# Second feed-forward of a ViT tower: the load of a chunk is issued one chunk sooner, in front of the store of the chunk three places back

## The chip, the cores and the metric

The kernel runs on one core of a Trainium2 chip. The metric is the time of the whole program on the device, in microseconds (us), lower is better. A run gives one number; the profile is of one further execution of the same program.

## The reference, cut to what matters

The model is a small vision transformer: patch embedding, attention, a feed-forward with four experts, a second attention, and a second feed-forward, each followed by a residual sum and a layer norm. The change is in the last stage alone, which computes this for 64 x 197 tokens of 192 features:

```
orig_out = gelu(x @ w1 + b1) @ w2 + b2                 # 192 -> 768 -> 192
gate_probs = softmax(xf @ router_w + router_b)         # 3 experts
topk_probs, topk_idx = top_k(gate_probs, 2)            # the two best, renormed
down = einsum('td,edr->ter', xf, w_down)               # rank 8 for each expert
up = einsum('ter,erd->ted', gelu(down), w_up)
moe_out = einsum('ted,te->td', up, comb_w)
h = layernorm(h + orig_out + moe_out)
```

## The kernel before

The tower runs as six phases, one behind the other; each writes its tokens to HBM and the next reads them. The last is `ffn` (line 830). It works on NC = 33 chunks of 384 tokens (3 tiles of 128 partitions, CT = 3). There is no scheduler: the order on each engine is the order in which the code is written. `run_steps` (line 57) calls a `body(t, i, front, core, tail)` for every chunk t on every engine, with two chunks for one turn of a hardware loop; i and j are the two buffers, j that of the chunks t - 1 and t + 1. "Body t" below is that call for chunk t.

What each engine does in body t:

- SyncE (SP, which issues the transfers): waits until the residual of chunk t - 1 is made, and issues the load of chunk t + 1 from HBM (`h`) into `f_xtok` (line 934); then waits until chunk t - 1 is normed, and issues its store to `out` (line 943).
- GpSimd (POOL): splits chunk t + 1 in two halves of fp16: `f_settle` (line 1188, one element, the first behind the wait for the load), the cast to the high half (1189) and the subtraction that gives the low half `f_xsp` (1191). Then the router's power `f_ex` (1208), `f_rstd` of chunk t - 1 (1211), and the residual `f_xres` of chunk t + 1 (1195), the last reader of its `f_xtok`.
- TensorE (PE): six steps n = 0 to 5. In each, the up product `f_U` of step n (lines 960 and 962) and the down product `f_Y` of two steps back (975 to 977). In step 3 the transposes of chunk t + 1 (line 987, `f_X`), which wait for `f_xsp`. In step 5, last in the body, the transposes of the routed low-rank part (line 1006, `f_G`), which wait for `f_lowc`.
- ScalarE (ACT): gelu `f_hid` (1040), its fp16 high half `f_hh` (1044) in each step; behind step 3's also the copies of the transposes to `f_xs` (1028, 1031).
- VectorE (DVE): in each step `f_hl` (1131) = `f_hid` - `f_hh`, for which the down product waits. In step 0 the router's choice, in step 1 the sum `f_acc` of chunk t - 1, in step 2 its statistics, in step 3 `f_kept`, `f_share`, `f_den` (1096 to 1104), in step 4 `f_comb`, `f_lowf`, `f_lowc` high and low (1109, 1111, 1118, 1121), in step 5 the normed `f_h` of chunk t - 1 (1145).

"hl of step 4" is the `f_hl` that VectorE makes in step 4, and so on.

Of the kernel before, what the change touches and what calls it, by code (L numbers as in the profile page):

```python
# [34 lines left out]
def wait(eng, semaphore, value):  # L35

    if isinstance(value, int) and value <= 0:
        return
    eng.wait_ge(semaphore, value)
# [17 lines left out]
def run_steps(eng, n, body):  # L57


    body(-1, 1, True, False, False)  # L60
    body(0, 0, n > 1, True, False)
    pairs = max(0, (n - 2) // 2)
    if pairs:
        with eng.Fori(0, pairs) as pair:
            body(pair * 2 + 1, 1, True, True, True)
            body(pair * 2 + 2, 0, True, True, True)
    for t in range(2 * pairs + 1, n + 1):
        body(t, t % 2, t + 1 < n, t < n, True)


def setup(nc, loads_all, consts_d, masks, ident, ident16, sem, sb, sums, scratch, fill_d, tokens):
# [758 lines left out]
def ffn(nc, NC, src_d, dst_d, W, ident16, sem, sb, pb):  # L830
# [68 lines left out]
    xres_ready = sem(n_("xres_ready"))  # L899
# [12 lines left out]
    def tok_view(d, t):  # L912
        s = slice(t * CHUNK, t * CHUNK + CHUNK) if isinstance(t, int) else bass.ds(t * CHUNK, CHUNK)
        return d[s, :].rearrange("(c p) f -> p c f", c=CT)

    def run(eng, body):

        def shifted(t, i, front, core, tail):
            if not isinstance(t, int) or t >= 0:
                body(t, i, front, core, tail)  # L920
        run_steps(eng, NC, shifted)
# [7 lines left out]
    with nc.Block() as block:  # L929

        @block.sync
        def _(sp):
            def load(t, i):
                sp.dma_start(xtok[i][:, :, :], tok_view(src_d, t)).then_inc(loaded[i], 16)  # L934

            def body(t, i, front, core, tail):
                j = 1 - i
                if front:
                    wait(sp, xres_ready, t)
                    load(t + 1, j)  # L940
                if tail:
                    sp.wait_ge(h_ready, CT * t)
                    sp.dma_start(tok_view(dst_d, t - 1), hout[j][:, :, :]).then_inc(stored[j], 16)  # L943

            load(0, 0)
            run(sp, body)
            for i in range(2):
                sp.wait_ge(stored[i], 16 * ((NC + 1 - i) // 2))

# [482 lines left out]
def expert_ffn(nc, NC, NB, src_d, dst_d, place_d, places, W, table, ident, sem, sb, pb):  # L1432
# [58 lines left out]
    def run(eng, body):  # L1491
        run_steps(eng, NC, body)
# [405 lines left out]
```

## Time and profile before

| | |
|---|---|
| median of 3 runs | 3482.71 us (3482.55 to 3487.35) |
| profiled execution | 3481.77 us |
| its span, first to last instruction | 3480.0 us |
| mean granted TensorE clock of the span | 0.933 |
| busy in the whole span: PE, DVE, ACT, POOL | 3027.6, 2419.6, 2165.3, 1762.7 us |
| last phase, first load issued to end | 3027.7 to 3480.0 us |
| of 100 us there, 3200 to 3300: PE, DVE, ACT, POOL busy | 83.9, 64.1, 63.0, 50.4 us |
| granted clock in that stretch | 1.00 |

A time is read as start and duration from the start of the span. The last phase is 13% of the span. TensorE is its busiest engine, with some 16 of 100 us idle.

### The profile page before, as it was taken

The page shows a single profiled execution, that of the slowest core. Times are in us where ns is not written, and L with a number is a line of the kernel's source. Part 1 is how long each engine was busy: PE and PEld are TensorE (multiplying, and loading weights), DVE is VectorE, ACT ScalarE, POOL GpSimd, SP SyncE. Part 2 cuts the span into 40 slices and gives each one's busy share as a digit, 9 for nine tenths or more (in the row PEclk, how much of TensorE's full clock was granted, in tenths as well). Part 3 has the DMA queues.
Part 4 walks back from the last instruction along what each step waited for, and adds up shares of the span by engine and source line. Part 5 has one row for each costly group of instructions (what it writes and reads, how often), then busy time and mean ns, then how long its engine had stood idle before and what let it go on. Part 6 is the DMA issues. An engine that isn't in the chain of part 4 may idle for free. (4 is left out here: it accounts for less than half of the span.)

```text
span 3480.0 us, 117897 instructions
## 1 busy us (share of the span) xinstructions
PE 3027.6 (87%) x42770; PEld 2283.9 (66%) x42771; DVE 2419.6 (70%) x5797; ACT 2165.3 (62%) x3872; POOL 1762.7 (51%) x2405
## 2 busy tenths in 40 slices
PE   3999999999996969999588888888888888688887
PEld 2777777777775947777366666666666666466666
DVE  3777777777773446666477777777777777466666
ACT  3777777777763246666266666666666666566665
POOL 1666666666665722222355555555555555445454
PEclk9999999999995579999699999999999999899999
DMA  5111111111113632222000000000000000011111
GB/s 184 41 48 52 49 47 52 49 47 52 51 32 102 189 89 70 71 71 69 17 19 16 20 16 16 16 20 16 16 16 20 17 16 17 23 41 41 47 41 44
DMA packets 168169, 162.15 MB, mean 47 GB/s; under 512 B 57422, under 2 KB 152497, under 8 KB 167441
## 3 DMA queue, kind: packets, MB, share of 16 engines
q1 hardware_dynamic: 140174, 129.41, 12.6%
q0 software_dynamic: 14992, 25.98, 2.4%
q10 hardware_dynamic: 12915, 5.56, 0.6%
q8 instruction: 59, 0.97, 0.1%
q14 instruction: 29, 0.24, 0.0%
HBM read 101.78 MB, written 59.13 MB: 46 GB/s over the span
## 5 line engine op out<-in xcount | busy, mean ns | idle before, releaser
L684 DVE TENSOR_REDUCE a_nmax<-a_F 69x2 f16<-69x786 f32 (+3 forms) x1152 | 1104.5, 979 | 353.0 <-PE a_F L487 201.3
L588 ACT ACTIVATE a_p<-a_S 128x788 f32<-128x788 f32 (+2 forms) x1152 | 884.8, 821 | 243.6 <-PE a_S L443 235.9
L397 PE MATMUL a_F<-a_xs,sb_attn_hi 128*128 128x197 f16 x2313 | 420.9, 266 | 12.0 <-DVE a_nmax L684 5.0
L748 POOL TENSOR_TENSOR a_settle<-a_settle 1x1 f32<-1x1 f32 x577 | 105.5, 183 | 637.2 <-DVE a_otok L698 255.0
L458 PE MATMUL a_F<-a_p,a_v 128*32 128x197 f32 (+1 forms) x6144 | 359.7, 350 | 0.2 <-DVE a_xtok L651 0.2
L397 PE MATMUL a_F<-a_xs,sb_attn_lo 128*128 128x197 f16 x1542 | 355.0, 265 | 0.0
L487 PE MATMUL a_F<-a_kq 32*128 32x197 f16 (+1 forms) x1536 | 210.7, 269 | 92.8 <-DVE a_nmax L684 62.0
L397 PEld LDWEIGHTS a_F<-a_xs,sb_attn_hi 128*128 128x128 f16 x2313 | 234.5, 103 | 67.2 <-issue 30.2
L821 POOL TENSOR_SCALAR a_h<-a_r,a_mv,a_rstd 128x192 f32<-128x192 f32 (+1 forms) x256 | 266.5, 1042 | 0.1
L809 POOL TENSOR_TENSOR a_xres<-a_xtok,sb_bo 128x384 f32<-128x384 f32 x128 | 128.4, 1003 | 246.5 <-DVE a_r L705 246.5
L487 PEld LDWEIGHTS a_F<-a_kq 32*128 32x128 f16 (+1 forms) x1536 | 82.1, 99 | 254.3 <-DVE a_nmax L684 134.2
L506 PE MATMUL a_F<-sb_wtok_hi,a_ph 128*69 128x192 f16 (+1 forms) x768 | 192.8, 251 | 60.0 <-POOL a_pl L784 48.5
L567 ACT ACTIVATE a_kq<-a_F,sb_masks 128x394 f16<-128x394 f32 (+1 forms) x128 | 64.8, 506 | 278.3 <-PE a_F L397 278.3
L458 PEld LDWEIGHTS a_F<-a_p,a_v 128*32 128x32 f32 (+1 forms) x6144 | 171.1, 114 | 98.2 <-issue 24.3
L443 PE MATMUL a_S<-a_kq 32*128 32x197 f16 (+1 forms) x6144 | 227.3, 254 | 2.9 <-ACT a_p L588 2.8
L1635 DVE TENSOR_TENSOR x_hl<-x_hid,x_hh 128x384 f16<-128x384 f32 x216 | 122.4, 567 | 134.4 <-ACT x_hh L1599 130.5
L1131 DVE TENSOR_TENSOR f_hl<-f_hid,f_hh 128x384 f16<-128x384 f32 x198 | 119.6, 604 | 118.9 <-ACT f_hh L1044 115.4
L487 PE MATMUL a_F<-a_kqs,a_kq 32*128 32x196 f16 (+1 forms) x1536 | 200.2, 255 | 0.0
L1696 POOL TENSOR_TENSOR x_rstd<-x_ve,x_mhalf 128x3 f32<-128x3 f32 x36 | 40.3, 1120 | 304.0 <-DVE x_ve L1664 304.0
L1595 ACT ACTIVATE x_hid<-x_U,sb_b 128x384 f32<-128x384 f32 x216 | 125.6, 581 | 106.2 <-PE x_U L1528 94.7
L506 PE MATMUL a_F<-sb_wtok_hi,a_pl 128*69 128x192 f16 (+1 forms) x768 | 190.8, 248 | 0.0
L506 PE MATMUL a_F<-sb_wtok_lo,a_ph 128*69 128x192 f16 (+1 forms) x768 | 190.7, 248 | 0.0
(245 smaller groups left out, 8718.4 us busy)
## 6 DMA issues: line engine op xcount, KB each, us to landing
a_patch<-xp SPq DMA_DIRECT2D x64, 591.0 KB, 3.8
x_xtok<-grouped SPq DMA_DIRECT2D x36, 384.0 KB, 3.3
h<-a_h SPq DMA_DIRECT2D x128, 96.0 KB
grouped<-x_h SPq DMA_DIRECT2D x36, 288.0 KB, 2.3
rt_xtok<-h SPq DMA_DIRECT2D x33, 288.0 KB, 3.1
f_xtok<-h SPq DMA_DIRECT2D x33, 288.0 KB, 3.0
out<-f_h SPq DMA_DIRECT2D x33, 288.0 KB, 2.4
h<-a_h SPq DMA_DIRECT2D x128, 51.8 KB
```

The lines of the kernel that those rows point to most:

```text
L397: ins = nc.tensor.matmul(out, l, rr, start=n == 0, stop=n == len(pairs) - 1, skip_group_check=True)
L443: ins = nc.tensor.matmul(S[0:m, h, kt * NT:kt * NT + NT], ks, part(kq[k], queries, heads_of(h), g, 0, NT), start=kt == 0 and keys == K1, s ...
L458: ins = nc.tensor.matmul(out[32 * h:32 * h + 32, 0:NT], v[0:m, kt, HG * g + h, :], probs[(k * U + g * BG + b) % SETS][kt][0:m, h, :], star ...
L487: ins = nc.tensor.matmul(out[:, hh, 0:NT] if own else out[:, hh, NT:NKEYS], part(kq[k], Q1, heads_of(h), which, t0, m), keys(h, which) if ...
L506: ins = nc.tensor.matmul(out[0:m, 0:E], x[:, kk, t0:t0 + m], w[:, kk, :], start=kk == 0 and third == 0, stop=kk == KD - 1 and third == 2)
L588: ins = nc.scalar.activation(probs[(k * U + idx) % SETS][kt][0:m, :, :], S[0:m, :, kt * NT:kt * NT + NT], ACT.Exp, scale=scale)
L684: ins = nc.vector.tensor_reduce(out=dst, in_=src, op=ALU.max, axis=AX.X, negate=True)
L809: ins = pool.tensor_tensor(xres[k][:, :, :], xtok[k][:, :, 0:E], W["bo"][:, :].unsqueeze(1).broadcast_to([P, 2, E]), ALU.add)
L821: ins = pool.tensor_scalar(hout[k][0:m, tt, :], r[0:m, tt, :], mv[0:m, tt, 0:1], rstd[0:m, tt:tt + 1], ALU.subtract, ALU.mult)
L1131: nc.vector.tensor_tensor(hl[n % 3][:, :], hid[n % 2][:, :], hh[n % 3][:, :], ALU.subtract).then_inc(hl_ready, 1)
L1595: nc.scalar.activation(hid[n % 2][:, :], U[n % 2][:, :], ACT.Gelu, bias=W["b1"][:, bass.ds(e * KD + n, 1)]).then_inc(gelu_done, 1)
L1635: nc.vector.tensor_tensor(hl[n % 3][:, :], hid[n % 2][:, :], hh[n % 3][:, :], ALU.subtract).then_inc(hl_ready, 1)
```

## The change

On SyncE the issue of loads is a chunk further ahead. Before, body t issued the load of chunk t + 1 and then the store of chunk t - 1. Now body t issues the load of chunk t + 2, into the buffer of chunk t, and then the same store. It waits until the residual of chunk t itself is made, the last reader of that buffer. Two loads (chunks 0 and 1) go out ahead of the bodies.

```
+def run_loads(eng, n, body):
+    body(0, 0, n > 2, False)
+    pairs = max(0, (n - 3) // 2)
+    if pairs:
+        with eng.Fori(0, pairs) as pair:
+            body(pair * 2 + 1, 1, True, True)
+            body(pair * 2 + 2, 0, True, True)
+    for t in range(2 * pairs + 1, n + 1):
+        body(t, t % 2, t + 2 < n, True)
...
-            def body(t, i, front, core, tail):
+            def body(t, i, front, tail):
                 j = 1 - i
                 if front:
-                    wait(sp, xres_ready, t)
-                    load(t + 1, j)
+                    sp.wait_ge(xres_ready, t + 1)
+                    load(t + 2, i)
                 if tail:
                     sp.wait_ge(h_ready, CT * t)
                     sp.dma_start(tok_view(dst_d, t - 1), hout[j][:, :, :]).then_inc(stored[j], 16)
 
             load(0, 0)
-            run(sp, body)
+            load(1, 1)
+            run_loads(sp, NC, body)
```

SyncE's queue in the last phase before, from its first load to the end of its loop. `f1_xtok0` and `f1_xtok1` are the two buffers of the loads, `h2` the tokens in HBM, `f1_h0` and `f1_h1` the two buffers of the stores; the rows of line 64 are the loop's head and back edge.

```order
L934 DMA f1_xtok0<-h2 128x3x192
L934 DMA f1_xtok1<-h2 128x3x192
L64 UNCONDITIONAL_BRANCH
L64 ISA
L934 ISA
L934 DMA f1_xtok0<-h2 128x3x192
L942 REGISTER_ALU
L943 ISA
L943 DMA out<-f1_h0 128x3x192
L934 ISA
L934 DMA f1_xtok1<-h2 128x3x192
```

The same stretch of the same queue now:

```order
L947 DMA f1_xtok0<-h2 128x3x192
L947 DMA f1_xtok1<-h2 128x3x192
L947 DMA f1_xtok0<-h2 128x3x192
L77 UNCONDITIONAL_BRANCH
L77 ISA
L947 ISA
L947 DMA f1_xtok1<-h2 128x3x192
L955 ISA
L956 ISA
L956 DMA out<-f1_h0 128x3x192
L947 ISA
L947 DMA f1_xtok0<-h2 128x3x192
```

Three loads stand ahead of the loop where two stood, and the first load in the loop is that of chunk 3 where it was that of chunk 2. The last body in the queue has a store alone where it had a load and a store; the number of loads and stores is the same. On PE, ACT, DVE and POOL the order of instructions is the same in both kernels, row for row, but for the line numbers.

## Rows read from the trace of the kernel before

**Rows 1.** Waits from 3100 to 3400 us: who waited for whom, total, times, longest.

```profile
POOL f_settle L1188 <- DMA f_xtok<-h: 154.8, 23, 7.0
PE f_X L987 <- POOL f_xsp L1191: 22.9, 22, 1.1
```

**Rows 2.** Timeline of PE, two chunks: start, duration, instruction, idle before and its releaser.

```profile
3205.72 0.37 PE L1006 MATMUL f_G<-sb_ident,f_lowc 128*96 128x128 f16 x3 [0.69 <-DVE f_lowc L1121]
3206.33 0.66 PE L960 MATMUL f_U<-f_xs,sb_w_hi 128*128 128x384 f16 x3 [0.25 <-issue]
...
3214.09 0.67 PE L987 MATMUL f_X<-sb_ident,f_xsp 128*128 128x128 f16 x9 [1.09 <-POOL f_xsp L1191]
...
3219.30 0.37 PE L1006 MATMUL f_G<-sb_ident,f_lowc 128*96 128x128 f16 x3 [0.68 <-DVE f_lowc L1121]
3219.50 0.65 PE L960 MATMUL f_U<-f_xs,sb_w_hi 128*128 128x384 f16 x3
```

**Rows 3.** Timeline of PE, start of the phase and the last of its loop.

```profile
3046.93 0.37 PE L1006 MATMUL f_G<-sb_ident,f_lowc 128*96 128x128 f16 x3 [1.01 <-DVE f_lowc L1121]
3047.25 0.66 PE L960 MATMUL f_U<-f_xs,sb_w_hi 128*128 128x384 f16 x3
...
3053.76 0.67 PE L987 MATMUL f_X<-sb_ident,f_xsp 128*128 128x128 f16 x9
...
3058.91 0.37 PE L1006 MATMUL f_G<-sb_ident,f_lowc 128*96 128x128 f16 x3 [0.64 <-DVE f_lowc L1121]
...
3459.63 0.37 PE L1006 MATMUL f_G<-sb_ident,f_lowc 128*96 128x128 f16 x3 [0.76 <-DVE f_lowc L1121]
```

**Rows 4.** A load's issue in SP's timeline; all loads in the page's DMA issues.

```profile
3208.11 0.38 SPq L934 DMA_DIRECT2D f_xtok<-h  x1
...
f_xtok<-h SPq DMA_DIRECT2D x33, 288.0 KB, 3.0
```

**Rows 5.** Timelines of DVE and POOL, the chunk of rows 2; POOL in chunk 1.

```profile
3212.27 0.56 DVE L1131 TENSOR_TENSOR f_hl<-f_hid,f_hh 128x384 f16<-128x384 f32 x1 [0.66 <-ACT f_hh L1044]
...
3212.34 1.63 POOL L1191 TENSOR_TENSOR f_xsp<-f_xtok,f_xsp 128x576 f16<-128x576 f32 x1
...
3055.99 1.41 POOL L1195 TENSOR_TENSOR f_xres<-f_xtok,sb_b 128x576 f32<-128x576 f32 x1
```

**Rows 6.** Timeline of DVE, step 4 of chunk 1.

```profile
3057.39 0.56 DVE L1131 TENSOR_TENSOR f_hl<-f_hid,f_hh 128x384 f16<-128x384 f32 x1 [0.93 <-ACT f_hh L1044]
...
3058.07 0.23 DVE L1111 TENSOR_TENSOR f_lowf<-f_low,f_comb 128x72 f32<-128x72 f32 x1
3058.34 0.26 DVE L1118 CAST f_lowc<-f_lowf 128x144 f16<-128x144 f32 x1
3058.63 0.23 DVE L1121 TENSOR_TENSOR f_lowc<-f_lowf,f_lowc 128x72 f16<-128x72 f32 x1
```

**Rows 7.** Timelines of DVE and POOL in chunk 0, where both work on SBUF at once.

```profile
3043.46 0.75 DVE L1096 SCALAR_TENSOR_TENSOR f_kept<-f_dropped,f_ex 128x9 f32<-128x9 f32 x1
3043.53 0.65 POOL L1189 CAST f_xsp<-f_xtok 128x576 f16<-128x576 f32 x1
3044.24 0.17 DVE L1099 SCALAR_TENSOR_TENSOR f_share<-f_ex,f_kept 128x9 f32<-128x9 f32 x1
3044.26 1.30 POOL L1191 TENSOR_TENSOR f_xsp<-f_xtok,f_xsp 128x576 f16<-128x576 f32 x1
```

**Rows 8.** Timelines of DVE and POOL, two chunks where the POOL cast meets hl.

```profile
3157.65 0.18 POOL L1188 TENSOR_TENSOR f_settle<-f_settle 1x1 f32<-1x1 f32 x1 [6.68 <-DMA f_xtok<-h]
3157.67 0.58 DVE L1131 TENSOR_TENSOR f_hl<-f_hid,f_hh 128x384 f16<-128x384 f32 x1
3157.78 0.99 POOL L1189 CAST f_xsp<-f_xtok 128x576 f16<-128x576 f32 x1
...
3344.85 1.13 DVE L1131 TENSOR_TENSOR f_hl<-f_hid,f_hh 128x384 f16<-128x384 f32 x1
3344.91 0.65 POOL L1189 CAST f_xsp<-f_xtok 128x576 f16<-128x576 f32 x1
```

## The prediction, made before the changed kernel had run

> **What bounds it now.** I read the waits of the last phase first. POOL waits for the load of a chunk, 154.8 us in 23 times, 6.7 each, and PE waits for POOL's split of it, 22.9 us in 22 times [rows 1]. Only the second is on the engine that is busiest. PE's timeline shows it: 1.09 us idle ahead of the transposes of every chunk [rows 2]. It also shows a second wait, 0.68 us ahead of `f_G`, for VectorE's `f_lowc`. These two are the places where PE's order is held, and I count a chunk from the first up product, U: U to transposes, transposes to `f_G`, `f_G` to the next U.
>
> In a steady chunk these are 3206.33 to 3214.09 = 7.76, 3214.09 to 3219.30 = 5.21, and 0.20 or, over the loop's back edge, 3206.33 - 3205.72 = 0.61 [rows 2]; 13.37 with the mean of the last two, 0.405.
>
> The phase itself holds the picture of a chunk without the first wait. Chunk 2 was loaded early, at the start of the phase, so in chunk 1 the transposes wait for nothing: U to transposes 3053.76 - 3047.25 = 6.51, transposes to `f_G` 5.15, together 11.66 [rows 3].
>
> Why is PE's wait 1.09 and so even? The split's subtraction starts 0.07 behind hl of step 2 and takes 1.63, and ends 1.14 after hl's end (3213.97 against 3212.83) [rows 5]. It begins to work when hl is done. VectorE and GpSimd exclude each other here, and this decides the case. Other rows say it from the other side: `f_kept`, nine elements, takes 0.75 under the POOL cast and ends 0.03 after it; an hl takes 1.13 instead of 0.56 when it meets the POOL cast and ends 0.42 after it (3345.98 against 3345.56) [rows 5, 7, 8]. An op that is held does its whole data part afterwards.
>
> **The change, part by part.**
>
> The issue. The load of chunk t + 2 now goes where the load of chunk t + 1 went, about 1.8 us after U (3208.11 - 3206.33), and lands 3.0 later [rows 2, 4]. It is wanted in the next body or late in this one, over 5 us after landing. POOL's wait goes to nothing. Nothing is added on SyncE: as many loads and stores, and no load waits behind anything that it did not wait behind before; the residual for which it now waits is ready in the chunk before. Cost nothing, and if the load were late by its whole latency, 3.0, it would still have cover.
>
> The gain. POOL no longer idles, and the split of a chunk runs right behind the residual before it, some 9 us ahead of its transposes. PE's 1.09 goes. Count from the first `f_G` to the last one of a loaded chunk, 3046.93 to 3459.63: 412.70 us in 31 chunks [rows 3]. Undisturbed, 31 x 11.66 + 31 x 0.405 = 374.0. The whole gain is 38.7 us, 1.29 for each of the 30 chunks that wait today.
>
> What takes its place. The split moves to a new place on VectorE's clock. The residual of chunk 1 ends at 3055.99 + 1.41 = 3057.40, and hl of step 4 starts at 3057.39 [rows 5, 6]. So from now on `f_settle`, the cast (0.65) and the subtraction (1.14 from where it may begin, and a lead of 0.13, as the cast's 0.65 has when it ends 0.52 behind an hl [rows 5, 8]) stand right over hl of step 4, `f_comb`, `f_lowf`, and the two `f_lowc`, the very chain for which PE waits at `f_G` [rows 2, 6]. Behind U, undisturbed, this chain is: hl 10.14 to 10.70, the low half of `f_lowc` ends 11.61, `f_G` 11.66.
>
> With the split over it, when hl is first and the cast second:
> - hl ends 10.70. The cast is held until then and ends 0.52 later, 11.22 (3158.77 against 3158.25 in [rows 8]).
> - `f_comb` stands behind hl as `f_kept` did and ends 0.03 after the cast, 11.25.
> - `f_lowf` starts 0.03 later, 11.28, and ends 11.51. The subtraction starts beside it, as in rows 7 beside `f_share`, and ends 1.14 after it, 12.65.
> - The cast to `f_lowc` starts 11.55. Whether it is held is not shown by any row. It has one input, but does 144 elements in 0.26 where 72 of two inputs take 0.23 [rows 6]: two elements at a time, so it may use what POOL uses. Held, it ends about 0.12 behind the subtraction, 12.77; the low half, 0.03 + 0.23 later, 13.03; `f_G` 13.09, which is 1.43 late.
> - Not held, only the low half is: it ends 12.74, `f_G` 12.79, 1.13 late.
>
> The Trainium skill, "SBUF — State Buffer", section "SBUF: two separate sides", calls this an exclusive lock: whichever of a VectorE op with two SBUF inputs and a GpSimd op starts first has the shared pair for its whole instruction, and the other fully blocks. By that rule the trace agrees (0.75 for nine elements), and it speaks against this change; by the opposite, a sharing of bandwidth, the sum would be close to the whole gain.
>
> **The sum.** 30 chunks x 1.43 = 42.9 late against 38.7 gained: +4.2 us. I take the held cast, since its row reads as two elements at a time. On the profiled execution, 3481.77, this is 3486.0; its median of runs is 0.94 higher, so 3487 for the median. The bounds of the sum: 30 x 1.13 gives -4.8, and the next paragraph's 30 x 1.67 gives +11.4.
>
> **The rivals.**
>
> *The cast goes first (slower).* `f_settle` begins with the end of the residual, and the cast about 0.09 behind the start of hl, by the 0.18 that `f_settle` takes and the 0.05 by which the cast overlaps its end. When the cast started 0.11 behind hl, hl was first and took 0.58; when it started 0.06 behind, the cast was first and hl took 1.13 [rows 8]. Mine is between the two. If the cast is first it ends at 10.88, hl 0.42 later at 11.30; the subtraction, pending, follows at once and ends 12.43; `f_comb` 12.46; the rest of the chain is 0.82 (0.03 ahead of 3058.07 to 3058.86, [rows 6]), 13.28; `f_G` 13.33, 1.67 late. 30 x 1.67 - 38.7 = +11.4: 3494.1. The point from which it decides is a start distance between 0.06 and 0.11.
>
> *The low cast isn't held (a little faster).* -4.8: 3477.9. Against it is its 0.26.
>
> *The gain comes through (faster).* If POOL's split lies elsewhere than I place it, for instance because the loop's back edge delays it by more than half a microsecond on GpSimd as it costs 0.4 on PE, or if small ops slip through, then half or all of 38.7 stays: 3463 to 3444. Against it: POOL has the 1.4 us residual to hide a back edge, and `f_kept` was held.
>
> *The transfer isn't what POOL waits for, and nothing changes.* The load lands 3.0 after its issue and the split follows; I give this 0.02.
>
> **Chances.** A measurement of this kernel can tell about 0.2%, 7 us. Forecast (hl first, low cast held) 0.36; low cast not held 0.14; the cast first 0.36; much of the gain stays 0.12; no effect 0.02. Faster by over 0.2%: 0.13, the fourth with a little of the second. Slower: 0.39, the third with a few of the first. Within: 0.48. The range leaves out the fourth case and takes in the others with the spread of runs: 3475 to 3497.
>
> **What would show it.** In the trace after, POOL's wait for the load should be gone and PE should go into the transposes without idle time, 6.5 behind U. hl of step 4 should take 0.56 (in the slower rival 1.1), `f_comb` over 0.6 instead of under 0.2, the subtraction some 1.35, the cast to `f_lowc` some 1.2 or, if it isn't held, 0.26 with the low half near 0.9. PE's wait ahead of `f_G` should be near 2.1 instead of 0.68, and a chunk 13.2 to 13.8. `f_kept`'s wait for `f_ex` should be gone, since the power no longer stands behind the split. I would be wrong if the POOL instructions don't follow each other from the residual on, or if VectorE's ops of step 4 keep their durations.

## The result, and the profile after

The changed kernel takes 3511.87 us (median of 4 runs, 3508.64 to 3515.04), the kernel before 3484.55 beside it (3482.55 to 3487.35). The ratio is 1.0075, interval 1.0061 to 1.0089: slower by 0.75%. The profiled execution took 3510.69 us against 3481.77, 28.9 more; its span is 3508.9.

Lines that the change moved have other numbers now: 960 is 974, 987 is 1001, 1006 is 1020 on PE; on VectorE and GpSimd each is 14 higher (`f_hl` 1145, `f_comb` 1123, the cast of the split 1203).

The waits of the last phase from 3100 to 3400 us, in the same view as [rows 1]:

```profile
POOL f_ex L1222 <- DVE f_eq L1097: 106.4, 21, 5.9
...
PE f_G L1020 <- DVE f_lowc L1135: 48.7, 21, 2.3
```

The two waits of [rows 1] are gone: nobody waits for the load in this stretch, and PE does not wait for the split. In their place is one of 2.3 us a chunk ahead of `f_G`, which was 0.68 [rows 2].

PE's timeline, two chunks, as in [rows 2]: `f_G` ends a chunk, `f_U` opens it, `f_X` are the transposes.

```profile
3213.50 0.37 PE L1020 MATMUL f_G<-sb_ident,f_lowc 128*96 128x128 f16 x3 [2.32 <-DVE f_lowc L1135]
3214.14 0.66 PE L974 MATMUL f_U<-f_xs,sb_w_hi 128*128 128x384 f16 x3 [0.27 <-issue]
...
3222.14 0.67 PE L1001 MATMUL f_X<-sb_ident,f_xsp 128*128 128x128 f16 x9
...
3228.97 0.56 PE L1020 MATMUL f_G<-sb_ident,f_lowc 128*96 128x128 f16 x3 [2.31 <-DVE f_lowc L1135]
```

Transposes to `f_G` are 6.83 where [rows 3] have 5.15 undisturbed and [rows 2] 5.21: 1.68 late. The first part is 8.00 in this chunk, where the undisturbed one has 6.51; that is not VectorE. The chunk before it has 6.49 there (transposes at 3206.66 behind a first up product at 3200.17); this one runs in part at half clock.

VectorE, step 4 of a chunk, then GpSimd over the same time, as in [rows 5 to 7]:

```profile
3210.30 1.16 DVE L1145 TENSOR_TENSOR f_hl<-f_hid,f_hh 128x384 f16<-128x384 f32 x1 [0.92 <-ACT f_hh L1058]
3211.38 1.24 DVE L1123 TENSOR_TENSOR f_comb<-f_kept,f_den 128x9 f32<-128x9 f32 x1
3212.65 0.23 DVE L1125 TENSOR_TENSOR f_lowf<-f_low,f_comb 128x72 f32<-128x72 f32 x1
3212.92 0.26 DVE L1132 CAST f_lowc<-f_lowf 128x144 f16<-128x144 f32 x1
```

```profile
3208.89 1.41 POOL L1209 TENSOR_TENSOR f_xres<-f_xtok,sb_b 128x576 f32<-128x576 f32 x1
3210.26 0.18 POOL L1202 TENSOR_TENSOR f_settle<-f_settle 1x1 f32<-1x1 f32 x1
3210.39 0.66 POOL L1203 CAST f_xsp<-f_xtok 128x576 f16<-128x576 f32 x1
3211.12 1.47 POOL L1205 TENSOR_TENSOR f_xsp<-f_xtok,f_xsp 128x576 f16<-128x576 f32 x1
```

The split stands where it was expected, right behind the residual. The cast begins 0.09 behind hl and goes first: hl ends at 3211.46, 0.41 after the cast. `f_comb`, nine elements, then takes 1.24 and ends 0.03 after the subtraction. The chain behind it is undisturbed. This is the rival "the cast goes first", piece by piece. It is so in nearly every chunk: over the whole run `f_comb` has this duration (ns, minimum, median, maximum, then the first and last start in us).

```profile
L1123 DVE TENSOR_TENSOR f_comb<-f_kept,f_den x33: 156/1234/1237, 3047.8 to 3498.7; 128x9 f32<-128x9 f32 x33
```

The granted clock of the phase, in windows (start and end, then length, busy time of PE, PEld, DVE, ACT and POOL, then PEclk, DMA share, GB/s): the long one, and two of ten windows of this kind.

```profile
3045.00:3488.00 443.00, 361.71 (x3560) 278.30 (x3557) 313.88 (x1029) 258.11 (x502) 193.64 (x185) 0.96 0.14 40
...
3215.40:3218.60 3.20, 3.20 (x30) 2.23 (x29) 1.56 (x8) 1.47 (x4) 0.84 (x1) 0.50 0.61 184
3229.00:3232.30 3.30, 3.30 (x17) 2.40 (x18) 1.25 (x4) 1.43 (x3) 0.00 (x0) 0.50 0.29 84
```

Between 3045 and 3488 there are ten such stretches in which the clock is 0.50, the lower of its two levels (1.2 against 2.4 GHz). The first begins at 3215.3, behind the idle time that ends at 3213.50; the eleven idle times of 2.3 us before that one brought none. The kernel before, in the phase from 3040 to 3475, had 1.00 throughout:

```profile
3040.00:3475.00 435.00, 367.62 (x3724) 279.25 (x3721) 285.74 (x1077) 274.24 (x522) 209.48 (x190) 1.00 0.14 42
```

**Where the 28.9 us are.** The first and the last `f_G` that [rows 3] have are now these:

```profile
3048.85 0.37 PE L1020 MATMUL f_G<-sb_ident,f_lowc 128*96 128x128 f16 x3 [1.20 <-DVE f_lowc L1135]
...
3488.56 0.37 PE L1020 MATMUL f_G<-sb_ident,f_lowc 128*96 128x128 f16 x3 [0.88 <-DVE f_lowc L1135]
```

That is 439.71 us against 412.70, 27.0 more. The waits removed are worth 38.7, and 30 times 1.68 is 50.4: 11.7 of the 27.0. The other 15.3 are put down to the ten stretches at half clock, 1.5 each, as the chunk above shows (8.00 against 6.51). The remaining 1.9 lie ahead of the first `f_G`; 0.9 of them ahead of the phase, whose first load is issued at 3028.57 where it was 3027.65.

### The profile page after: what moved, and what is told of

The parts are those of the page before. It is cut to its first block and busy times, and to the rows that moved or that the text cites. A ratio compares the mean times of both kernels' runs of the same rounds, so it can differ in the third digit from the quotient of the medians.

```text
span 3508.9 us, 117897 instructions
## 1 busy us (share of the span) xinstructions
PE 3037.2 (87%) x42770; PEld 2294.7 (65%) x42771; DVE 2462.9 (70%) x5797; ACT 2160.2 (62%) x3872; POOL 1756.9 (50%) x2405
## 5 line engine op out<-in xcount | busy, mean ns | idle before, releaser
L1145 DVE TENSOR_TENSOR f_hl<-f_hid,f_hh 128x384 f16<-128x384 f32 x198 | 130.4, 659 | 123.6 <-ACT f_hh L1058 120.0
```

What stands on the lines that cost most here:

```text
L1145: nc.vector.tensor_tensor(hl[n % 3][:, :], hid[n % 2][:, :], hh[n % 3][:, :], ALU.subtract).then_inc(hl_ready, 1)
```

## Experiments

### The split held until VectorE has written f_lowc

```
             def split(t, i):
                 pool.wait_ge(loaded[i], loads_until(t, i))
                 wait(pool, xT_done, 2 * t)
+                wait(pool, gate_step, GS * (t - 1))
```

> The changed kernel, but GpSimd's split of a chunk waits until VectorE has written the low half of f_lowc of the chunk under way, so it runs some 11.7 behind the first up product instead of 10.1, past the chain that PE waits for. Theory (GpSimd's split over VectorE's step 4 is the cost): f_comb takes 0.16 again, PE's wait ahead of f_G is 0.64, the transposes still wait for nothing, a chunk takes 12.07 and the clock stays at 1.00: 38 us under the kernel before, near 3446. Rival (the earlier loads or their place in SP's queue cost the time): as the changed kernel, near 3512.

3451.4 us (4 runs, 3449.74 to 3453.33) against 3484.5; ratio 0.9904 (0.9888 to 0.9921). The same loads at the same place in SP's queue, and 60 us less than the changed kernel: the rival falls. The transposes wait for nothing, `f_comb` takes 0.16, and `f_G` follows the transposes by 5.15 again:

```profile
3205.10 0.67 PE L1001 MATMUL f_X<-sb_ident,f_xsp 128*128 128x128 f16 x9
...
3210.25 0.37 PE L1020 MATMUL f_G<-sb_ident,f_lowc 128*96 128x128 f16 x3 [0.64 <-DVE f_lowc L1135]
...
3217.13 0.67 PE L1001 MATMUL f_X<-sb_ident,f_xsp 128*128 128x128 f16 x9
...
3222.47 0.37 PE L1020 MATMUL f_G<-sb_ident,f_lowc 128*96 128x128 f16 x3 [0.82 <-DVE f_lowc L1135]
```

The forecast was 3446, 5 less. The split now stands over `f_h`: the cast starts at 3210.71 and the subtraction ends at 3212.72. VectorE's timeline, and below it the same `f_h` in the changed kernel:

```profile
3210.63 2.49 DVE L1159 TENSOR_SCALAR f_h<-f_acc,f_mv,f_rstd 128x192 f32<-128x192 f32 x3
3213.04 0.55 DVE L1145 TENSOR_TENSOR f_hl<-f_hid,f_hh 128x384 f16<-128x384 f32 x1
```

```profile
3213.83 0.95 DVE L1159 TENSOR_SCALAR f_h<-f_acc,f_mv,f_rstd 128x192 f32<-128x192 f32 x3
```

The three `f_h` took 0.95 in the changed kernel where GpSimd was idle; here they take 2.49, and hl of step 0, which needs `f_hh` from 3212.76, starts at 3213.04, 0.28 behind it, where an `f_hl` otherwise follows `f_hh` by 0.03. On PE this costs 0.35 us in every second chunk: the one that starts at 3210.25 lasts 12.22, of which 5.34 lie behind the transposes, where the version with the split behind `f_ex`, further down, has 11.86 and 5.16. The chunks between lose nothing. That is some 5 us in 30 chunks. I had taken `f_h`, with one input, as free.

### The split held until VectorE has made f_acc

```
                 wait(pool, xT_done, 2 * t)
+                wait(pool, y_read, t - 1)
```

> The changed kernel, but GpSimd's split waits for VectorE's f_acc of the chunk before, about 4.8 behind the first up product, which is where it ran in the kernel before. The loads stay a chunk early. Theory (place of the split): PE waits 1.1 ahead of the transposes and 0.7 ahead of f_G again, a chunk of 13.4, time of the kernel before within 4 us, 3484. Rival (the loads themselves): near 3512.

3487.31 us (10 runs, 3482.01 to 3490.78) against 3484.5; ratio 1.0004 (0.9995 to 1.0014): the time of the kernel before, with the loads of the changed one. The waits of before are back, 25.1 us in 23 times and 15.6 in 23:

```profile
POOL f_settle L1203 <- DVE f_acc L1166: 147.9, 22, 6.9
...
PE f_X L1001 <- POOL f_xsp L1206: 25.1, 23, 1.1
...
PE f_G L1020 <- DVE f_lowc L1135: 15.6, 23, 0.7
```

The early load costs nothing here, within the 5 us that the interval leaves; what GpSimd does with it does.

### PE kept busy ahead of f_G

```
                     if n == LOWT:
+                        for _ in range(32):
+                            nc.tensor.matmul(G[:, 256:256 + P], w1h[:, 0, 0:P], xs[i][:, 0, 0:P],
+                                             start=True, stop=True, skip_group_check=True)
                         pe.wait_ge(gate_step, GS * (t + 1))
```

> The changed kernel with 32 extra matmuls of 128 columns on PE in every chunk, ahead of its wait for f_lowc, into a part of PSUM that nothing reads: 1.7 us of the 2.3 that it idles there. VectorE and GpSimd keep their chain. Theory (of the 28 us, 12 are the chain's 1.68 a chunk less the wait removed, and 16 are the ten stretches at half clock that the idle time brings): the clock stays at 1.00, f_G still 6.83 behind the transposes, time 12 us over the kernel before and some 3 for chunks that did not idle so long, near 3499. Rival (the half clock has nothing to do with the idle time, or the extra work brings more of it): 3512 or more.

3497.62 us (6 runs, 3494.41 to 3500.7); ratio to the kernel before 1.0035 (1.0022 to 1.0047), and 14.2 under the changed kernel although PE has 1,056 matmuls more. `f_G` is as late behind the transposes as in the changed kernel (3216.95 - 3210.11 = 6.84), and the clock of the phase is 1.00:

```profile
3210.11 0.67 PE L1001 MATMUL f_X<-sb_ident,f_xsp 128*128 128x128 f16 x9
...
3216.95 0.37 PE L1023 MATMUL f_G<-sb_ident,f_lowc 128*96 128x128 f16 x3 [0.54 <-DVE f_lowc L1138]
```

```profile
3045.00:3494.00 449.00, 420.26 (x4778) 341.95 (x4775) 326.83 (x1077) 267.80 (x522) 200.43 (x190) 1.00 0.14 41
```

So the idle time of 2.3 us a chunk is what brings the half clock, and the half clock is worth about half of the loss. The other part, 13 us here, is the chain's.

### A memset between f_settle and the cast

```
+    pad = sb(n_("pad"), [1, 2], F32)
...
                 pool.tensor_tensor(settle[:, 1:2], settle[:, 0:1], settle[:, 0:1], ALU.add)
+                pool.memset(pad[:, :], 0.0)
                 pool.tensor_copy(xsp[:, :, 0:E], xtok[i][:, :, :]).then_inc(xhi_ready, 1)
```

> The changed kernel with one memset of two elements on GpSimd between f_settle and the cast, so that the cast starts 0.14 to 0.18 behind hl of step 4 instead of 0.09. Theory of the prediction (up to 0.06 behind the cast is first, from 0.11 on hl is): hl takes 0.56, f_G comes 13.1 behind the first up product if the cast to f_lowc is held, 12.8 if not, against 13.3 in the changed kernel; time 4 us over the kernel before or 5 under it, and more by what half clock is left. Rival (once GpSimd has the port it keeps it through the operations behind): hl takes 1.2 again and the time is that of the changed kernel, 3512.

3493.93 us (8 runs, 3489.8 to 3495.01); ratio 1.0026 (1.0015 to 1.0036), 18 under the changed kernel for one more instruction. VectorE, then GpSimd:

```profile
3210.92 0.56 DVE L1146 TENSOR_TENSOR f_hl<-f_hid,f_hh 128x384 f16<-128x384 f32 x1 [0.92 <-ACT f_hh L1059]
3211.41 0.62 DVE L1124 TENSOR_TENSOR f_comb<-f_kept,f_den 128x9 f32<-128x9 f32 x1
3212.06 0.23 DVE L1126 TENSOR_TENSOR f_lowf<-f_low,f_comb 128x72 f32<-128x72 f32 x1
3212.33 1.21 DVE L1133 CAST f_lowc<-f_lowf 128x144 f16<-128x144 f32 x1
```

```profile
3211.01 0.09 POOL L1204 MEMSET f_pad<- 1x2 f32 x1
3211.05 0.95 POOL L1205 CAST f_xsp<-f_xtok 128x576 f16<-128x576 f32 x1
3212.09 1.34 POOL L1207 TENSOR_TENSOR f_xsp<-f_xtok,f_xsp 128x576 f16<-128x576 f32 x1
```

The cast starts 0.13 behind hl, a little less than the 0.14 to 0.18 expected, and hl goes first. From there the durations are those that the prediction gave for its forecast: hl 0.56, `f_comb` over 0.6, the subtraction 1.34 for 1.35, the cast to `f_lowc` held, 1.21 for 1.2. PE's rows give the sum:

```profile
3207.29 0.67 PE L1002 MATMUL f_X<-sb_ident,f_xsp 128*128 128x128 f16 x9
...
3213.86 0.37 PE L1021 MATMUL f_G<-sb_ident,f_lowc 128*96 128x128 f16 x3 [2.06 <-DVE f_lowc L1136]
```

6.57 behind the transposes, with 6.51 ahead of them, as in most chunks, 13.08 for 13.09 forecast. The time is 9 over the kernel before where the chain gives 4; four stretches at half clock are left, 1.5 each:

```profile
3185.70:3189.00 3.30, 3.06 (x16) 2.04 (x15) 1.02 (x4) 1.43 (x3) 0.00 (x0) 0.50 0.31 92
```

The expectation named as a rival that GpSimd keeps the port through the operations behind. A memset of two elements, which reads nothing, might also end that, so this run alone doesn't show that the distance decides. But in all chunks traced in which the cast meets hl, in every run, the distance sorts the outcomes. With `f_settle` directly ahead of the cast, the cast was first whenever it started 0.06 or 0.08 to 0.10 behind hl (once in the kernel before, 30 times in the changed one, 30 times with PE kept busy), and hl was first at 0.11 (once, [rows 8]); with the memset, hl was first 30 times at 0.12 to 0.13.

### Two buffers, and the split behind f_ex

```
-    xsp = sb(n_("xsp"), [P, CT, 2 * E], F16)
+    xsp = [sb(n_(f"xsp{i}"), [P, CT, 2 * E], F16) for i in range(2)]
...
-                wait(pool, xT_done, 2 * t)
+                wait(pool, xT_done, 2 * (t - 1))
...
             residual(0, 0)
+            split(1, 1)
...
-                if front:
-                    split(t + 1, j)
                 if core:
                     pool.wait_ge(gate_step, GS * t + 4)
                     pool.tensor_tensor(ex[:, :, :], base_e[:, :, :], below[:, :, :], ALU.pow).then_inc(ex_ready, 1)
+                if not isinstance(t, int) or t + 2 < NC:
+                    split(t + 2, i)
```

> The changed kernel with two buffers of f_xsp, and GpSimd's split of chunk t + 2 in body t, right behind f_ex, where it was that of chunk t + 1 ahead of f_ex. This uses the earlier loads (they land 4.8 behind the first up product, f_ex ends at 5.35). The cast runs 5.4 to 6.05, hl of step 2 (5.93) waits 0.1 for it or holds the subtraction, which runs to about 7.8 beside the statistics, and step 4 of VectorE has GpSimd's port to itself, as have f_h and hl of step 0, which the first version that waits for f_lowc left held by 0.25 a chunk. Theory (what counts is which VectorE ops the split stands over): f_G 11.7 behind the first up product, a chunk of 12.07 to 12.2, 3446 to 3450, under the 3451 of that version. Rival (some other cost of an early split, or hl of step 2 held so that the chain behind it slips): 3455 or more.

3447.09 us (4 runs, 3442.82 to 3448.84) against 3486.53; ratio 0.9887 (0.9868 to 0.9905): the fastest version, 1.1% under the kernel before. GpSimd's timeline, and VectorE's statistics (BATCH_NORM_STATS2) at the same time:

```profile
3199.96 0.65 POOL L1203 CAST f_xsp<-f_xtok 128x576 f16<-128x576 f32 x1
3200.69 1.48 POOL L1205 TENSOR_TENSOR f_xsp<-f_xtok,f_xsp 128x576 f16<-128x576 f32 x1
```

```profile
3200.95 0.86 DVE L1171 BATCH_NORM_STATS2 f_st<-f_acc 128x6 f32<-128x192 f32 x3
```

The subtraction is held a little by hl of step 2 (1.48 for 1.27) and then runs beside the statistics, which take what they take in the changed kernel with GpSimd idle (0.87 at 3222.04). Step 4 is undisturbed, and a chunk takes 11.86 or, over the back edge, 0.4 more:

```profile
3206.18 0.37 PE L1020 MATMUL f_G<-sb_ident,f_lowc 128*96 128x128 f16 x3 [0.64 <-DVE f_lowc L1135]
...
3218.04 0.37 PE L1020 MATMUL f_G<-sb_ident,f_lowc 128*96 128x128 f16 x3 [0.64 <-DVE f_lowc L1135]
```

This version needs the change: in body t it splits chunk t + 2, and the kernel before issues that load only in body t + 1. The split starts about 5.3 behind the first up product, half a microsecond after the load lands.

## Why the prediction was wrong

**The gain, right.** The transposes wait for nothing, 6.5 behind the first up product, and the version that pays no price for it is 39 us under the kernel before, for 38.7 worked out.

**The transfers, right.** They cost nothing, as the second experiment shows.

**The place of the split and what it holds, right.** It runs behind the residual and over VectorE's step 4. The chain's price was worked out for both orders, 1.43 and 1.67. Both were met when their order was: 13.08 behind the first up product with the memset, 6.83 behind the transposes (1.68 late) in the changed kernel. That the cast to `f_lowc` is held, which no row of before showed, is shown by its 1.21.

**Which of the two goes first, wrong.** This is the first step that failed. The prediction put the start distance at 0.09, and it is 0.09. It bounded the turning point between 0.06 and 0.11 and took the side of hl. At 0.09 the cast is first, chunk after chunk (the median of `f_comb` is 1.234), and at 0.13 hl is. The rival, which had the same 0.36 as the forecast, happened: 1.68 late for 1.43, some 7.5 us, and its 3494 would have been inside the range. [rows 7] had such a case already: `f_kept` starts 0.07 ahead of the cast and is held. The Trainium skill, "SBUF — State Buffer", section "SBUF: two separate sides", whose rule the prediction uses, gives the pair to whichever op starts first. The measurement differs: hl starts 0.09 ahead and goes second. What the trace bears out of that rule is that one blocks the other, not that the order of the starts decides.

**The clock, missing.** This is the second and larger failure. The sum took PE's work at the clock of before. PE's idle time ahead of `f_G` was written down as going from 0.68 to some 2.1, and nothing was made of it. Idle times of 2.3 brought ten stretches at the lower level, 15 us, and of 2.1 four, each counted in the one profiled execution; 1.1 and 0.7 a chunk, as before, brought none, nor did 2.3 filled with other matmuls. The range ended at 3497 because this term was missing. On the profiled execution, the forecast's 4.2, the 7.5 of the order, the 15.3 and the 1.9 ahead of the first `f_G`, which nothing here explains, make up the 28.9. The Trainium skill, "TensorE: Matmul & The Clock Gate", section "Part 1: The HAM clock gate (the "warmup" mystery)", says that "the default state is throttled, and activity releases the throttle". By that rule the trace agrees: the clock was 1.00 throughout the phase once PE was given work in the same idle time.

What stays open is the rule by which the cast goes first. Where neither engine has an op running as the two come, 0.07 is enough: the subtraction that starts 0.07 behind hl waits [rows 5]. Here `f_settle` was still running when hl came (3210.26 and 0.18 against 3210.30), and hl, though 0.09 ahead of the cast, was passed over; so was `f_kept` in [rows 7], and the hl of 3344.85 in [rows 8] that starts 0.06 ahead. The turning point lies between 0.10 and 0.11 in the rows, with one case at 0.11. Why it lies there, and what `f_settle` has to do with it, no experiment separates.

## What to carry to other kernels

A wait on a transfer that is removed lets the engine behind it run earlier, and the question is what it then stands beside: write down the neighbour's instructions at the new time, and which of them use the same port. Where the new place costs idle time on TensorE, price the clock too, not the idle time alone. And where the split can be put by a semaphore or by order, put it beside instructions that don't contend (here the layer norm's statistics): the same early load was worth +27 us, nothing, -33 or -39.

## What the runs showed of the hardware

- A TENSOR_SCALAR from SBUF to SBUF with one tensor input is held by GpSimd too: three `f_h` took 2.49 us under the cast and the subtraction against 0.95 alone. So is a CAST, 1.21 against 0.26. Three BATCH_NORM_STATS2 beside the subtraction were not, 0.86 against 0.87.
- A memset of two elements on GpSimd, which moved the cast from 0.09 to 0.13 us behind hl, decided between 13.33 and 13.08 us a chunk, and with the clock 18 us of the kernel.
- Idle times of 2.3 us a chunk, each behind some 11 us of nearly unbroken work on PE, brought the clock down to 0.50 ten times in 30 chunks, at 1.5 us each.
